# Decoder layer with routed experts: another order of the work on GpSimd within a group

### Which function is being tuned?

```python
x = _layernorm(x + self_attention(x))                      # 64 x 128 tokens, width 128, causal, one head
x = _layernorm(x + cross_attention(x, context, mask))      # 16 heads of 64, 120 keys and a null key
x = _layernorm(x + ffn(x))                                 # 8 experts, the best 2 for each token

def cross_attention(x, context, mask):
    q = layer_norm(x, g_norm) @ Wq
    k, v = split(context @ Wkv)                            # a null key and value are put ahead
    attn = softmax(q @ k.T, masked)
    return layer_norm((attn @ v) @ Wout, g_out)

def ffn(x):
    top_v, top_i = top_k(x @ Wg.T, 2)
    gates = softmax(top_v)
    pos = cumsum(onehot(top_i)) - 1                        # the place in the expert's list; over cap is dropped
    batches[expert, pos] = x
    y = (gelu(batches @ W1a) * (batches @ W1b)) @ W2
    return sum of gates * y[expert, pos]
```

### What was edited?

The norm of the next group's x1 is cut in two: its rsqrt (`self_rstd`) stays at its place in step 3, and the context split comes directly behind it; the squares and the second rsqrt, which only the softmax scale needs (`self_scale`), move to the end of the step. The scatters of the four batches of the group before were two batches (four DMAs) at the end of step 0 and two in step 1; now they are one batch at the end of step 0, one in step 1 between the output's rsqrt and the scale, one behind that scale, and one behind x2's rsqrt. The copy of x1 for later residuals moves from the end of step 1 to the end of step 2.

```diff
-            def self_norm(g):
+            def self_rstd(g):
 
                 pool.wait_ge(s["r1_var"], g + 1)
+                rsqrt(rs1[:], mv1[:, :, 1], lnt[:, 0, :]).then_inc(s["x1_rstd"], 1)
+
+            def self_scale(g):
+
                 var = mv1[:, :, 1]
-                rsqrt(rs1[:], var, lnt[:, 0, :]).then_inc(s["x1_rstd"], 1)
                 pool.wait_ge(s["x1_rstd"], g + 1)
                 chain.link(pool.tensor_tensor(lnt[:, 1, :], rs1[:], rs1[:], ALU.mult))
                 chain.link(pool.tensor_tensor(lnt[:, 2, :], lnt[:, 1, :], var, ALU.mult))
                 rsqrt(rn1[:, 1, :], lnt[:, 2, :], lnt[:, 0, :]).then_inc(s["x1_norm"], 1)
...
                     if p:
                         norm_probs(cnt, (k + 1) % 2, 1)
                     if k == 3 and more(g):
-                        self_norm(g + 1)
+                        self_rstd(g + 1)
+                        pool.wait_ge(s["v_done"], GB * g + GB)
+                        split_ctx(g + 1)
                     if q:
                         pool.wait_ge(s["out_var"], GB * g + (k - 1))
                         rsqrt(rs_o[:], mv_o[:, 1:2], lne_o[:]).then_inc(s["out_rstd"], 1)
-                    if k == 3 and more(g):
-                        pool.wait_ge(s["v_done"], GB * g + GB)
-                        split_ctx(g + 1)
+                    if k == 1 and places(g):
+                        scatter(1)
                     if c:
                         norm_probs(cnt + 1, k % 2, 0)
                     if k == 3 and more(g):
                         pool.wait_ge(s["scores_done"], 2 * GB * (g + 1))
                         select(g + 1)
+                        self_scale(g + 1)
                     if k == 0 and places(g):
                         pool.wait_ge(s["slots_done"], g - 1)
                         pool.wait_ge(s["xs_filled"], 16 * SLOTS // FILL_ROWS)
                         alone(pool)
-                        for b in range(GB // 2):
-                            scatter(b)
+                        scatter(0)
                     if k == 1 and places(g):
-                        for b in range(GB // 2, GB):
-                            scatter(b)
+                        scatter(2)
                     if k == 1 and routes(g):
                         pool.wait_ge(s["r2_var"], g)
                         rsqrt(rs2[:], mv2[:, :, 1], lne2[:]).then_inc(s["x2_rstd"], 1)
-                    if k == 1 and (not isinstance(g, int) or g < NG):
+                    if k == 1 and places(g):
+                        scatter(3)
+                    if k == 2 and (not isinstance(g, int) or g < NG):
...
                         pool.tensor_copy(x1_late[:], x1[:, 1:GB, :]).then_inc(s["x1_saved"], 1)
```

More of the change, by code:

```diff
@@ L513, in self_norm @@
                 rsqrt(rn1[:, 1, :], lnt[:, 2, :], lnt[:, 0, :]).then_inc(s["x1_norm"], 1)
-            self_norm(0)
+            self_rstd(0)
+            self_scale(0)
             pool.wait_ge(s["wv_in"], 16)
```

### What did one profiled run look like?

One profiled execution on the slowest core, in us unless ns is written; L12 is line 12 of the kernel. 1 busy time (PEld: TensorE's weight loads), 2 busy tenths in 40 slices (PEclk: granted clock), 3 DMA queues, 4 the chain that ended last, 5 costly groups with the idle time before them and its releaser, 6 DMA issues. The chain is left out here.

```text
span 1345.3 us, 28337 instructions
## 1 busy us (share of the span) xinstructions
PE 1158.9 (86%) x9795; PEld 988.3 (73%) x9795; DVE 938.5 (70%) x2016; ACT 714.6 (53%) x1124; POOL 736.6 (55%) x846
## 2 busy tenths in 40 slices
PE   5899989999999999998999999999983399999900
PEld 4778877888888878787888888887873288887700
DVE  3568787878778787878787887878773255454456
ACT  3666656566565656565656656565641133333225
POOL 4234473745545464637465554646463267777767
PEclk6999999999999999999999999999987599999955
DMA  7552310100001010101000000100000123333368
GB/s 237 194 190 68 131 42 13 38 16 29 24 21 31 13 31 13 39 9 41 16 29 22 23 24 21 31 13 24 3 23 24 56 77 99 94 90 93 107 214 258
DMA packets 70763, 84.78 MB, mean 63 GB/s; under 512 B 8922, under 2 KB 52963, under 8 KB 70720
## 3 DMA queue, kind: packets, MB, share of 16 engines
q1 hardware_dynamic: 61504, 67.28, 16.2%
q0 software_dynamic: 9216, 16.94, 3.8%
HBM read 39.84 MB, written 46.43 MB: 64 GB/s over the span
## 5 line engine op out<-in xcount | busy, mean ns | idle before, releaser
L528 POOL TENSOR_TENSOR P<-P,rec 128x968 f32<-128x968 f32 x128 | 230.9, 1804 | 244.6 <-DVE rec L881 244.4
L869 DVE TENSOR_REDUCE top<-ps_scores 128x8 f32<-128x968 f32 x128 | 147.7, 1154 | 86.9 <-PE ps_scores L1159 82.0
L595 POOL DMA_INDIRECT result_rows<-kT,qT x160 | 156.8, 980 | 71.9 <-issue 70.1
L672 ACT ACTIVATE P<-shifted,rn 128x968 f32<-128x968 f32 x128 | 140.8, 1100 | 92.7 <-DVE shifted L872 92.7
L534 POOL DMA_INDIRECT routed_rows<-routed,slot x128 | 129.0, 1008 | 107.2 <-DVE slot L922 67.8
L1073 PE MATMUL ps_turned<-ident,P 128*121 128x128 f32 x1024 | 146.9, 288 | 30.0 <-POOL P L528 29.8
L879 DVE TENSOR_REDUCE total<-P 128x8 f32<-128x968 f32 x128 | 148.0, 1156 | 29.5 <-ACT P L672 26.0
L1073 PEld LDWEIGHTS ps_turned<-ident,P 128*121 128x121 f32 x1024 | 124.2, 187 | 52.0 <-POOL P L528 35.2
L872 DVE TENSOR_TENSOR shifted<-ps_scores,top 128x968 f32<-128x968 f32 x128 | 149.3, 1166 | 5.5
L626 ACT ACTIVATE PT<-ps_turned 121x1024 f32<-121x1024 f32 x128 | 130.6, 1020 | 36.6 <-PE ps_turned L1073 33.4
L1173 PE MATMUL ps_values<-PT,V 121*64 121x128 f32 x2048 | 146.1, 283 | 1.7 <-ACT PT L626 1.5
(11 more groups left out here) (196 smaller groups left out, 2395.6 us busy)
## 6 DMA issues: line engine op xcount, KB each, us to landing
routed_rows<-unused SPq DMA_DIRECT2D x20, 520.0 KB, 5.8
qT<-routed_rows SPq DMA_DIRECT2D x40, 260.0 KB, 2.7
result_rows<-zeros SPq DMA_DIRECT2D x16, 512.0 KB, 5.3
qT<-result_rows SPq DMA_DIRECT2D x16, 512.0 KB, 5.4
xT<-in_xT_dram SPq DMA_DIRECT2D x16, 256.0 KB, 2.9
x_raw<-in_x_dram SPq DMA_DIRECT2D x16, 256.0 KB, 2.8
tokens_x<-routed SPq DMA_DIRECT2D x16, 256.0 KB, 2.3
P<-tokens_x SPq DMA_DIRECT2D x16, 256.0 KB, 4.5
```

What stands on the lines that cost most here:

```text
L528: pool.tensor_tensor(part, part, rec[half][:].unsqueeze(2).broadcast_to([T, HH, KEYS]), ALU.mult).then_inc(s["probs_normed"], 1)
L595: pool.indirect_dma_start(out=ys_d, out_offset=bass.IndirectOffsetOnAxis(ap=xg[u % RING][:, r, D:D + 1].bitcast(I32), axis=0), in_=yg[u % ...
L672: nc.scalar.activation(P[k % 2][:, HH * half:HH * (half + 1), :].rearrange("p h j -> p (h j)"), shifted[half][:].rearrange("p b h j -> p ( ...
L869: chain.link(v.tensor_reduce(top[:], scores, AX_X, ALU.max))
```

### How long did it take before?

| what | value |
| --- | --- |
| time, median of 3 runs | 1346.19 us (1345.42 to 1348.1) |
| the profiled execution, its time | 1347.06 us |
| its span in the profile | 1345.3 us |
| mean granted TensorE clock | 0.937 |
| busy: PE, DVE, ACT, POOL | 86%, 70%, 53%, 55% |
| HBM read, written | 39.84 MB, 46.43 MB |

### What happened to the run time?

Run time went down by 1.1%.

The changed kernel takes 1330.97 us (median of four runs, 1330.31 to 1331.92) against 1346.78 us before (four runs, 1345.42 to 1348.1): the ratio is 0.9887, with a 95% interval of 0.9875 to 0.9900. That is 15.8 us less. The profiled execution has a span of 1329.2 us against 1345.3, and a mean granted clock of 0.948 against 0.937.

What follows compares the result with a forecast made beforehand. TensorE was taken to bound the repeated groups; 0.2 to 0.5 us plus the split's 0.7 gave about 0.9 us in each of 14 groups, 12 to 13 us, so 1333.5 us, range 1319 to 1346.

Steps and rivals of the forecast that it cites:

- The split, 0.7 us a group: x1 norm on GpSimd: context split placed ahead of squares and second rsqrt comes over 2 us sooner, covering TensorE's 0.7 us wait.
- The first scale of step 1, 1.9 us freed: Step 1 on GpSimd: two scatters ahead instead of four, scale starts 2.5 us sooner, covering TensorE's 1.9 us wait.
- The freed time given back in step 2: Step 2: last scatter issued 1.4 us later, landing near 556.8; VectorE, ready two microseconds sooner, must wait to write x2.
- the 0.2 to 0.5 us are that were left: Of the 1.9 us freed in step 1, 0.2 to 0.5 us a group remains after x2's write waits for the scatters.
- what holds x2 if the landing doesn't: If VectorE isn't held at x2's write, up to 2 us a group come through, near 1319 us.
- The strongest way to the other side: Last scatters land about 1 us later; step 2's loss exceeds the split's gain by 0.4 us a group, 1352 us; slower 0.12.

### Why was the prediction right in its time, and right in only two of its three reasons?

**The result.** 1333.5 us were forecast, in 1319 to 1346, and 1330.97 us measured, against 1346.78 before. The sum was 0.9 us in each of 14 groups; the traces show 1.12 (a period of 60.75 us instead of 61.87).

**What the gain is.** Two moves on GpSimd carry the 15.8 us. The context split directly behind x1's rsqrt takes away a wait of TensorE for it: with that part alone the kernel took 1336.5 us, 9.7 less, with a period 0.71 us shorter. The copy of x1, moved from step 1 to step 2, lets the next scale of probabilities start 0.4 us sooner, and so VectorE's write of x2 beside it ends 0.4 us sooner: with that alone the kernel took 1342.3 us, 4.0 less, and with it put back the changed kernel took 1336.8 us, 5.8 more. The scatters in pairs, the largest part of the edit, bring nearly nothing: split and pairs without the copy's move took 1336.8 us, as much as the split alone, and pairs with the copy 1340.7 us, 1.6 under the copy alone, which is inside the spread of the executions (the periods differ by 0.06 us).

**The split, 0.7 us a group: right.** The wait for the context's low part, 9.6 us in TensorE's list of before, isn't there after, and all of its 0.7 us arrive in the period.

**The first scale of step 1, 1.9 us freed: right for that point.** TensorE's second turning of step 1 (it transposes the probabilities, once a half) comes 1.93 us sooner. The prediction missed what comes next. At the first turning of step 2 the gain is down to 1.18 us, since the second scale of step 1 starts no sooner behind the pair of scatters now put ahead of it. Then it grows to 2.40 us: the output's residual on VectorE used to start beside GpSimd's scale and took 1.89 us; now a pair of scatters stands between rsqrt and scale, the residual runs in 0.33 us ahead of the scale, and the next shift of scores comes sooner.

**The freed time given back in step 2: right.** It was said that the last pair of scatters, behind x2's rsqrt, would be issued 1.4 us later and land near 556.8 us by the clock of the trace before, and that VectorE would wait for that, ready about 2 us sooner, before it writes x2. In the trace after, x2's write starts at 549.08 us, which is 556.8 by the clock of the trace before (the same work stands 7.7 us earlier in the trace after), and the wait is 2.58 us. x2's write starts no sooner in its group than before, so the pairs bring nothing to what stands behind it. That the landing became a limit only by the change is shown by a tile of its own for x2, which no scatter reads: 1346.7 us in the kernel before, no gain, and 1320.7 us in the changed one, 10.3 less.

**The step that failed: whose the 0.2 to 0.5 us are that were left.** The prediction left them "of the first 1.9 us", as the pairs' net gain. The size was right (0.40 at the first scores of step 3), the owner wrong; that the total came out so near is luck. The pairs leave x2's start where it was; what is left is that the write lasts 1.26 us instead of 1.75, and that is the copy's. The prediction gave the copy's move no term at all. For the change without that move its argument would have forecast the same 1333.5 us, and 1336.8 were measured.

**A second step that failed: what holds x2 if the landing doesn't.** Up to 2 us a group were to come through then, near 1319 us (its own sum of 2.5 us a group would give 35 us, near 1311). With x2 in its own tile the time of 1320.7 us looks like it, but the period fell by only 0.5 us, 5.9 us in twelve groups; the rest of the 10.3 us came from the last groups and from behind them. Behind the landing stood a second hold of nearly the same length, GpSimd's scale, beside which the write stands still (3.39 us long instead of 1.26). Only with the last pair of scatters moved behind that scale too did the period fall by another 1.87 us, to 58.36, and the time to 1295.3 us. That run starts the scale sooner and takes it out of the write's way at once; which of the two carries the gain stays open.

The Trainium skill, on the page "SBUF — State Buffer", section "Who interferes with whom", has a rule for such a hold: VectorE and GpSimd share one pair of ports to SBUF, the memory on the chip that the engines compute in, an instruction of VectorE with two SBUF inputs, or in a mode that uses both of its ports, contends for it, and the one that comes second waits for the other's whole instruction. For the output's residual, which has two SBUF inputs, the trace of before agrees: it began at 547.10 us and ended 0.16 us behind the scale of 547.04 to 548.83, 1.89 us long, and the same instruction begun ahead of a scale took 0.31 us. For the write of x2 the traces show the hold (976 ns instead of 334 for the instruction that began 0.9 us behind the start of a scale), but not that the order of starting decides it: in the kernel with x2 in its own tile the instruction that stood still had begun 0.7 us ahead of the scale.

**The strongest way to the other side** was a landing 1 us later than reckoned. It didn't come: in the two groups looked at, the scatters land 2.3 us behind their start, at most 2.5; in 200 to 1000 us the longest took 2.8. The Trainium skill, on the page "DMA: Bandwidth & Descriptors", section "Anatomy of one DMA — SWDGE (gpsimd) path", gives a DMA issued by GpSimd a fixed cost of about 2.0 us. The trace agrees roughly; the number used is the trace's 2.3.

### What carries over to other kernels?

When an operation is moved later on an engine that is off the critical path, ask who waits for its completion and not only for its issue: here VectorE's write into a tile that the scatters still read got a wait of 2.6 us, and what the new places of two pairs of scatters had freed was gone within the period. Give each small move of an edit its own term: a copy of 0.5 us ahead of GpSimd's scale was worth more (4.0 us) than the pairs of scatters (at most 1.6 us). A hold that is taken away can have another of nearly its length behind it; a tile of its own for the writer took the first away, and only the place of GpSimd's scale the second.

### What did the hardware show unexpectedly?

- One instruction of VectorE took 0.31 us alone and, at its median, 1.89 us beside GpSimd's scale of 1.8 us; the longest, 2.43 us, began beside a scale with two copies right behind it. Source line view of the kernel before, 200 to 1000 us, durations in ns as min/median/max:

```profile
L972 DVE SCALAR_TENSOR_TENSOR r<-centred,rs_o,x_late x39: 311/1892/2429, 203.3 to 980.5; 128x128 f32<-128x128 f32 x39
L972 DVE SCALAR_TENSOR_TENSOR r<-centred,rs_o,x x13: 309/311/313, 250.9 to 994.3; 128x128 f32<-128x128 f32 x13
```

- In the kernel with x2 in a tile of its own, one writing instruction of x2 in each repeated group stood still from before GpSimd's scale began. In the group shown it is the third of four. It began at 544.40 us, 0.27 us into the issue of the last scatter (544.13 to 545.10), and the scale began at 545.12. The issue of a scatter alone didn't hold such a write: in the last group of the same run no scale follows the scatter, three of the four instructions began during its issue, and none took over 346 ns. The tile's view in 544.5 to 546.5 us, then the timeline of the last group:

```profile
L950 DVE TENSOR_SCALAR x_own<-r,mv,rs x1: 2630/2630/2630, 544.4 to 544.4; 128x128 f32<-128x128 f32 x1
...
1011.36 1.11 DVE L950 TENSOR_SCALAR x_own<-r,mv,rs 128x128 f32<-128x128 f32 x4 [5.59 <-POOL rs L503]
1011.52 1.16 POOL L538 DMA_INDIRECT routed_rows<-routed,slot  x1 [0.20 <-issue]
```

  Why an instruction that began 0.7 us ahead of the scale is held until its end stays open.
- The granted clock of TensorE was 1.00 in some groups of the kernel before and 0.97, a short part of them at 1.2 instead of 2.4 GHz, in eight others. Six of the eight had the same period, 61.87 to 61.91 us, and two took 62.16. Windows of the kernel before (stretch, us, busy us of each engine with counts, granted clock, DMA share, GB/s):

```profile
230.00:291.80 61.80, 59.22 (x534) 50.47 (x533) 49.61 (x108) 38.25 (x60) 33.13 (x38) 0.97 0.08 24
...
539.30:601.20 61.90, 57.99 (x533) 49.30 (x533) 49.75 (x108) 38.23 (x60) 33.20 (x37) 1.00 0.09 24
```

The slower matmuls fill 1.2 us more of the group and shorten TensorE's waits by about as much. That isn't free wherever the period is shorter: in the kernel with the copy's move alone the three groups at 0.97 took 61.79 to 62.15 us, and the nine at 1.00 took 61.50 or less. In the changed kernel all groups from 106 us on have 1.00. So TensorE's busy time fell by 13.1 us (1158.9 to 1145.8) with the same matmuls, and its busy time and its waits can't be compared between the kernels without the clock. Why the dips ended stays open.
